# Last layer of a two-layer decoder: TensorE subtracts the softmax row maximum, one exponential per unit, row sums from columns of ones

### Which function is being tuned?

```python
s = jnp.einsum('bthd,bshd->bhts', q, k) * scale
s = jnp.where(mask, s, NEG)
a = jax.nn.softmax(s, axis=-1)
o1 = jnp.einsum('bhts,bshd->bthd', a, v1)
o2 = jnp.einsum('bhts,bshd->bthd', a, v2)
...
attn1 = causal_attn_pair(q1, k1, v1, v2, mask, scale)
attn2 = causal_attn_pair(q2, k2, v1, v2, mask, scale)
...
attn_freq = f1 - lambda_full * f2
...
attn = attn * jax.lax.rsqrt(jnp.mean(attn * attn, axis=-1, keepdims=True) + EPS) * rms_weight
```

### What does the change do?

TensorE adds the negated row maximum, as an fp32r product of the identity with the maxima broadcast over 64 columns, to the scores in their bank (`take_max`, last in each iteration). ScalarE then takes one exponential of 128 x 512 per unit, with no bias and no sum, where it took eight of 128 x 64. Each head pair's value block gets a column of ones beside each 16 value columns (34 columns wide for 32), so the value product gives the row sums too. The output banks are now assigned by `m` (half of the heads) and not by `c` (128 tokens), and VectorE scales in four pieces per block for two. The copies of transposed exponentials, three of eight on VectorE before, are all on ScalarE. VectorE's row maximum is first in its iteration, where it followed `scale` and `rms_end`.

```diff
 SUB = 2 * H1
+VW = 2 * D1 + 1
...
-                ("yg", [P, 2, TC, DIM]), ("v_bd", [P, 2, TC, 2, H1, 32]),
+                ("yg", [P, 2, TC, DIM]), ("v_bd", [P, 2, TC, 2, H1, 2 * VW]),
...
-                ("nmx", [P, 2, USUB]), ("rs", [P, 2, TC, SUB]), ("rin", [P, TC, SUB]), ("ss", [P, 2 * H1]), ("ssr", [P, 2 * H1]),
+                ("nmx", [P, 2, USUB], f32r), ("rin", [P, 2, SUB // 2]), ("ss", [P, 2 * H1]), ("ssr", [P, 2 * H1]),
@@ -1909,6 +1910,11 @@
         zero_c = T["zero_c"]
         chain = Chain(pool, S["p_chain"], 0, 0)
         pool.memset(v_bd[:, :, :, :, :, :], 0.0).then_inc(A["s_set"], 1)
+        pool.wait_ge(A["s_set"], A_SET + 4)
+        for o in range(2):
+            at = VW * o + 2 * D1
+            pool.memset(v_bd[SEQ * o:SEQ * o + SEQ, :, :, :, :, at:at + 1], 1.0).then_inc(A["s_set"], 1)
+            pool.wait_ge(A["s_set"], A_SET + 5 + o)
         power(1, 0)
         for t in range(-1, NBLK + 3):
             for u in range(NUNIT):
@@ -2001,6 +2007,13 @@
                              k_bd[:, g % 2, :, :].rearrange("p a b -> p (a b)"),
                              start=False, stop=True, skip_group_check=True).then_inc(S["s_done"], 1)
 
+        def take_max(g):
+
+            pe.wait_ge(S["mx_ready"], g + 1)
+            nc.tensor.matmul(p_s[g % 2][:, :], ident_r[:, :],
+                             nmx[:, g % 2, :].unsqueeze(2).broadcast_to([P, USUB, SEQ]),
+                             start=False, stop=True, skip_group_check=True).then_inc(S["sub_done"], 1)
+
         def turn_exp(g):
             pe.wait_ge(S["p_exp"], g + 1)
             wait(pe, S[f"e_read{g % 2}"], g // 2)
@@ -2016,19 +2029,19 @@
             pe.wait_ge(S[f"e_read{g % 2}"], g // 2 + 1)
             if u == 0:
                 pe.wait_ge(S["a_read"], PA["val", b] + 1)
-            if u % 4 == 0:
-                wait(pe, S["os_ready"], 2 * (b - 1) + c + 1)
+            if u % 2 == 0:
+                wait(pe, S["os_ready"], 4 * b + 2 * c + m - 1)
             for q in range(4):
-                h = 4 * (2 * m + hf) + q
+                h, at = 4 * (2 * m + hf) + q, 2 * VW * (4 * hf + q)
                 for s in range(2):
                     rows = slice(SEQ * s, SEQ * s + SEQ)
-                    mm = nc.tensor.matmul(p_o[c][rows, h * 32:h * 32 + 32],
+                    mm = nc.tensor.matmul(p_o[m][rows, at:at + 2 * VW],
                                           et[:, g % 2, q * P + SEQ * s:q * P + SEQ * s + SEQ],
                                           v_bd[:, b % 2, c, s, h, :], start=True, stop=True)
             mm.then_inc(S["pv_done"], 1)
 
         def mix(b):
-            pe.wait_ge(S["d_ready"], 2 * (b + 1))
+            pe.wait_ge(S["d_ready"], 4 * (b + 1))
             done = tenant("b", "circ", b)
             for c in range(TC):
                 mm = nc.tensor.matmul(p_b[:, c * DIM:c * DIM + DIM], circ[:, :], d[:, c, :],
@@ -2072,6 +2085,7 @@
             mm.then_inc(done, 1)
 
         pe.wait_ge(A["d_const"], 16 * (A_CONST + NCONST))
+        pe.wait_ge(S["idr_ready"], 1)
         for t in range(-1, NBLK + 3):
             for u in range(NUNIT):
                 g = NUNIT * t + u
@@ -2098,9 +2112,13 @@
                         val(t + 1)
                     if 2 <= u < 6:
                         qk(t + 1, u - 2)
+                if units(g + 1):
+                    take_max(g + 1)
 
     def scalar_constants(act):
         def constants(r):
+            if r == 27:
+                nc.scalar.activation(ident_r[:, :], ident[:, :], ACT.Copy).then_inc(S["idr_ready"], 1)
             if r == 29:
                 act.wait_ge(A["time_chain"], 8 + 2)
                 nc.scalar.activation(lam_s[:, 2:4], lam_s[:, 0:2], ACT.Exp).then_inc(A["keep_exp"], 1)
@@ -2108,18 +2126,10 @@
 
     def scalar(act):
         def exps(g):
-            b, u = g // NUNIT, g % NUNIT
-            c, m, hf = UT[u]
-            act.wait_ge(S["mx_ready"], g + 1)
+            act.wait_ge(S["sub_done"], g + 1)
             wait(act, S["e_done"], g - 1)
-            if u % 4 == 0:
-                wait(act, S["os_ready"], 2 * (b - 2) + c + 1)
-            for j in range(USUB):
-                at = USUB * (2 * m + hf) + j
-                ins = nc.scalar.activation(ex[:, g % 2, j, :], p_s[g % 2][:, j * SEQ:j * SEQ + SEQ], ACT.Exp,
-                                           bias=nmx[:, g % 2, j:j + 1],
-                                           accum_out=rs[:, b % 2, c, at:at + 1])
-            ins.then_inc(S["p_exp"], 1)
+            nc.scalar.activation(ex[:, g % 2, :, :].rearrange("p a b -> p (a b)"), p_s[g % 2][:, :],
+                                 ACT.Exp).then_inc(S["p_exp"], 1)
 
         def apply(n, b, src, dst, ready):
             act.wait_ge(RSTD[n][0], RSTD[n][1] + b + 1)
@@ -2148,12 +2158,12 @@
 
             act.wait_ge(S["a_done"], PA["val", b] + 1)
             wait(act, S["pv_done"], NUNIT * (b - 1))
-            act.wait_ge(A["s_set"], A_SET + 4)
+            act.wait_ge(A["s_set"], A_SET + 6)
             pm = p_a[:, :].rearrange("p (c h e) -> p c h e", c=TC, e=16)
             for s in range(2):
                 for o in range(2):
                     ins = nc.scalar.activation(
-                        v_bd[SEQ * o:SEQ * o + SEQ, b % 2, :, s, :, 16 * o:16 * o + 16],
+                        v_bd[SEQ * o:SEQ * o + SEQ, b % 2, :, s, :, VW * o:VW * o + 2 * D1],
                         pm[SEQ * s:SEQ * s + SEQ, :, :, :], ACT.Copy)
             ins.then_inc(S["a_read"], 1)
 
@@ -2182,7 +2192,7 @@
                 g = NUNIT * t + u
                 if units(g):
                     exps(g)
-                if units(g - 2) and u not in (0, 2, 6):
+                if units(g - 2):
                     copy_exp(g - 2)
                 if u == 0 and blocks(t - 2):
                     at_copy(t - 2)
@@ -2299,30 +2309,27 @@
 
         def row_max(g):
             dve.wait_ge(S["s_done"], g + 1)
-            wait(dve, S["p_exp"], g - 1)
+            wait(dve, S["sub_done"], g - 1)
             p = p_s[g % 2][:, :].rearrange("p (a b) -> p a b", b=SEQ)
             nc.vector.tensor_reduce(nmx[:, g % 2, :], p, AX.X, ALU.max, negate=True
                                     ).then_inc(S["mx_ready"], 1)
 
-        def copy_exp(g):
-            dve.wait_ge(S["e_done"], g + 1)
-            wait(dve, S["pv_done"], g - 1)
-            nc.vector.tensor_copy(et[:, g % 2, :], p_e[g % 2][:, :]).then_inc(S["e_read0"], 1)
-
-        def scale(b, c):
-
-            dve.wait_ge(S["pv_done"], NUNIT * b + 4 * c + 4)
-            ch(nc.vector.reciprocal(rin[:, c, :], rs[:, b % 2, c, :]))
-            ch(nc.vector.tensor_scalar(rin[:, c, 1:SUB:2], rin[:, c, 1:SUB:2], neg_lam[:, 0:1], None,
-                                       ALU.mult))
-            o4 = osc[:, c, :].rearrange("p (h e) -> p h e", e=16)
-            nc.vector.tensor_tensor(o4, p_o[c][:, :].rearrange("p (h e) -> p h e", e=16),
-                                    rin[:, c, :].unsqueeze(2).broadcast_to([P, SUB, 16]), ALU.mult
+        def scale(b, c, m):
+
+            at = 4 * b + 2 * c + m
+            dve.wait_ge(S["pv_done"], 2 * at + 2)
+            acc = p_o[m][:, 0:SUB // 2 * VW].rearrange("p (h e) -> p h e", e=VW)
+            ch(nc.vector.reciprocal(rin[:, m, :].unsqueeze(2), acc[:, :, 2 * D1:VW]))
+            ch(nc.vector.tensor_scalar(rin[:, m, 1:SUB // 2:2], rin[:, m, 1:SUB // 2:2], neg_lam[:, 0:1],
+                                       None, ALU.mult))
+            o4 = osc[:, c, m * P * 2:m * P * 2 + 2 * P].rearrange("p (h e) -> p h e", e=16)
+            nc.vector.tensor_tensor(o4, acc[:, :, 0:2 * D1],
+                                    rin[:, m, :].unsqueeze(2).broadcast_to([P, SUB // 2, 16]), ALU.mult
                                     ).then_inc(S["os_ready"], 1)
-            dve.wait_ge(S["os_ready"], 2 * b + c + 1)
+            dve.wait_ge(S["os_ready"], at + 1)
             wait(dve, S["b_done"], PB["circ", b - 1] + 1 if b else 0)
-            nc.vector.tensor_tensor(d[:, c, :].rearrange("p (h e) -> p h e", e=16),
-                                    o4[:, 0:SUB:2, :], o4[:, 1:SUB:2, :], ALU.add
+            nc.vector.tensor_tensor(d[:, c, m * P:m * P + P].rearrange("p (h e) -> p h e", e=16),
+                                    o4[:, 0:SUB // 2:2, :], o4[:, 1:SUB // 2:2, :], ALU.add
                                     ).then_inc(S["d_ready"], 1)
 
         def rms(b):
@@ -2394,16 +2401,14 @@
         for t in range(-1, NBLK + 3):
             for u in range(NUNIT):
                 g = NUNIT * t + u
-                if units(g - 2) and u in (0, 2, 6):
-                    copy_exp(g - 2)
-                if u == 3 and blocks(t - 1):
-                    scale(t - 1, 1)
+                if units(g + 1):
+                    row_max(g + 1)
+                if u in (1, 3) and blocks(t - 1):
+                    scale(t - 1, 1, u // 2)
                 if u == 7 and blocks(t - 1):
                     rms_end(t - 1)
```

(14 more changed lines are left out.)

### What did one profiled run look like?

One profiled execution on the slowest core, in us unless ns is written; L12 is line 12 of the kernel. 1 busy time (PEld: TensorE's weight loads), 2 busy tenths in 40 slices (PEclk: granted clock), 3 DMA queues, 4 the chain that ended last, 5 costly groups with the idle time before them and its releaser, 6 DMA issues.

```text
span 1355.9 us, 25392 instructions
## 1 busy us (share of the span) xinstructions
PE 1122.7 (83%) x8338; PEld 960.4 (71%) x8338; DVE 918.3 (68%) x2195; ACT 567.1 (42%) x1998; POOL 539.5 (40%) x575
## 2 busy tenths in 40 slices
PE   6999999889899998966686999997588887788753
PEld 6898898888888888855575888885356655555532
DVE  5757778687877778687763557654367688787753
ACT  5533343333433242413242333332187776667631
POOL 1112222333424343343330556667134455563564
PEclk9999999999999999976897999998699898898876
DMA  5410010101010100106564777766200000000000
GB/s 169 133 65 23 1 41 1 61 14 56 18 49 22 39 27 19 47 30 190 157 198 146 144 143 116 116 113 84 70 17 9 24 17 24 16 17 9 16 24 16
DMA packets 72663, 84.13 MB, mean 62 GB/s; under 512 B 11720, under 2 KB 62632, under 8 KB 72408
## 3 DMA queue, kind: packets, MB, share of 16 engines
q1 hardware_dynamic: 55608, 60.74, 15.1%
q0 software_dynamic: 14592, 19.41, 8.5%
q10 hardware_dynamic: 2336, 2.36, 0.5%
HBM read 49.90 MB, written 32.58 MB: 61 GB/s over the span
## 4 chain that ended last, share of the span: by engine, by line
PE 38%; DVE 28%; DMA 12%; issue 9%; ACT 6%; POOL 5%; SPq 2%; DVEq 0%; POOLq 0%; ACTq 0%
PE bank L514 4%; PE bank L1987 4%; PE bank L515 4%; PE bank L516 4%; DMA yt<-y_sb,xe 3%; DMA xs<-xg,slot 3%; PE bank L575 3%; PE bank L1501 3%; DMA x_sh<-y_sb,xe 2%; PE bank L2000 2%; DVE at_lo L924 2%; DVE k_st L2295 2%; ACT ex L2119 2%; DMA xe<-xs 1%; PE bank L563 1%
## 5 line engine op out<-in xcount | busy, mean ns | idle before, releaser
L741 ACT ACTIVATE qk<-bank,b_col 128x256 f32<-128x256 f32 x256 | 107.1, 471 | 220.4 <-PE bank L516 218.0
L2119 ACT ACTIVATE ex<-bank,nmx 128x64 f32<-128x64 f32 x512 | 153.9, 353 | 70.8 <-DVE nmx L2304 63.8
L414 POOL TENSOR_TENSOR probs<-shifted,rowinv 64x512 f32<-64x512 f32 x64 | 71.0, 1109 | 276.4 <-DVE rowinv L912 209.7
L514 PE MATMUL bank<-xt_hi,w_hi 128*128 128x256 f32 x512 | 153.9, 301 | 5.3 <-DVE w_lo L876 4.9
L515 PE MATMUL bank<-xt_lo,w_hi 128*128 128x256 f32 x512 | 147.6, 288 | 0.0
L516 PE MATMUL bank<-xt_hi,w_lo 128*128 128x256 f32 x512 | 147.1, 287 | 0.0
L1885 POOL TENSOR_TENSOR k_bd<-k_st,bd_mask 128x512 f32<-128x512 f32 x64 | 69.7, 1094 | 153.0 <-PE bank L2000 136.2
L2119 ACT ACTIVATION_READ_ACCUMULATOR ex<-bank,nmx 128x1 f32 x512 | 123.0, 247 | 0.0
L757 ACT ACTIVATE at_hi<-bank,b_col 128x256 fp32r<-128x256 f32 x128 | 53.7, 471 | 134.2 <-PE bank L575 134.2
L1557 ACT ACTIVATE act_e<-bank 128x176 f32<-128x176 f32 x112 | 35.5, 317 | 173.4 <-PE bank L1447 173.4
L514 PEld LDWEIGHTS bank<-xt_hi,w_hi 128*128 128x128 f32 x512 | 101.2, 198 | 6.4 <-issue 4.5
(11 more groups left out here) (300 smaller groups left out, 3256.5 us busy)
## 6 DMA issues: line engine op xcount, KB each, us to landing
xe<-xs SPq DMA_DIRECT2D x80, 136.0 KB
e_stage<-w_up SPq DMA_DIRECT2D x18, 352.0 KB
terms<-w_qkv SPq DMA_DIRECT2D x12, 512.0 KB, 4.8
down<-w_down SPq DMA_DIRECT2D x16, 176.0 KB
xs<-zero SPq DMA_DIRECT2D x17, 136.0 KB, 2.5
yt<-zero ACTq DMA_DIRECT2D x1, 2176.0 KB, 8.3
xin<-x SPq DMA_DIRECT2D x8, 256.0 KB, 3.1
terms<-w_o SPq DMA_DIRECT2D x4, 512.0 KB, 4.8
```

The lines of the kernel that those rows point to most:

```text
L414: pool.tensor_tensor(probs[r, :, SEQ * s:SEQ * s + SEQ], expd[r, :, :], rowinv[r, :].unsqueeze(2).broadcast_to([SEQ, TC * GH, SEQ]), ALU.m ...
L514: nc.tensor.matmul(out, l_hi, r_hi, start=start, stop=False, skip_group_check=True)
L741: ins = nc.scalar.activation(qk[:, par, hh, o, :], p_proj[hh % 2][:, o * TOK:o * TOK + TOK], ACT.Identity, bias=b_col[:, o, h:h + 1])
L2119: ins = nc.scalar.activation(ex[:, g % 2, j, :], p_s[g % 2][:, j * SEQ:j * SEQ + SEQ], ACT.Exp, bias=nmx[:, g % 2, j:j + 1], accum_out=rs[ ...
```

### What were the times without the change?

| what | value |
|---|---|
| time, median of 3 (lowest to highest) | 1359.13 us (1353.56 to 1360.8) |
| span of the profiled execution | 1355.9 us |
| busy over the whole span: PE, DVE, ACT, POOL | 83%, 68%, 42%, 40% |
| exponentials of layer 1, first and last start | 984.5 and 1298.8 us |
| exponentials and accumulator reads, all 512 of each | 153.9 and 123.0 us busy |
| row maxima (DVE), all 64 | 683 ns each |
| 1140 to 1180 us: PE, DVE, ACT, POOL busy | 31.60, 34.15, 25.55, 22.52 of 40 us |
| the same stretch: granted TensorE clock | 0.93 |

### What was expected?

No single engine was taken as full; TensorE, with most work, stood in waits. Per block 3.1 - 1.8 - 0.5 = about 0.8 us, some 6 for eight, plus 5 for filling and draining: 1359 - 11 = 1348; predicted 1347, 8 in 10 within 1328 to 1364.

### Faster or slower?

Change in run time: -2.9%.

| | before | changed |
|---|---|---|
| time, median (lowest to highest), us | 1359.97 (1353.56 to 1361.43) | 1316.82 (1315.29 to 1321.15) |
| ratio to before, 95% interval | | 0.9708, 0.9669 to 0.9746 |
| span of the profiled execution, us | 1355.9 | 1314.2 |
| first to last row maximum of layer 1, us | 983.8 to 1291.6: 307.8 | 978.5 to 1252.6: 274.1 |

The change is worth 2.9%, some 40 us by the ratio. I forecast 1347 us, and at best 1328.

What follows compares the result with a forecast made beforehand.

Steps and rivals of the forecast that it cites:

- Where the kernel waits: Middle of layer 1: no engine full; TensorE waits per block for exponentials (0.79, 2.35 us) and VectorE's scaled attention (2.02 us).
- The size of the exponential waits: TensorE in layer 1: with the maximum first, both waits for exponentials, 3.1 us per block, should go.
- The wait for the scaled attention: TensorE's 2.02 us wait per block: the maximum ahead of VectorE's attention scaling lengthens it by up to 0.7 us.
- VectorE's scaling in four pieces: VectorE per block: about 1.6 us more, from small operations that hardly shrink (635 ns for 16 columns); three copies (2.1 us) go.
- The product on TensorE: One added fp32r product of 512 columns per unit: about 0.22 us each in a pipelined list, 1.8 us per block.
- Filling and draining the pipeline: Where a unit's chain of maximum, exponentials and transposes is exposed: perhaps 5 us more gain.
- The clock: TensorE in layer 1: the prediction had no term for its clock.
- My term for the idle time: TensorE's waits per block: 3.1 us less for exponentials, against 0.5 us more in the net for VectorE.
- My rival for the other side: TensorE waits in order for maximum, then exponential; late VectorE (u = 3 to 7): 1.5 us more idle per block, 1368 us; slower 0.16.

### Why was the prediction wrong?

The kernel went from 1359.97 to 1316.82 us, 0.9708 (0.9669 to 0.9746). I had forecast 11 us of gain, and some 40 came. The main cause of what was measured is a chain at the end of each block of layer 1: VectorE scaled the attention, then the outputs, and only then took the row maximum; eight exponentials of together 2.33 us followed, and TensorE stood still for them up to 3.8 us and ran at half clock after that. The change breaks this chain twice, by taking the maximum first and by making the exponential 0.60 us long. The order and the rest of the change are each worth more than half of the gain by themselves: moving only the two lines of the row maximum, with all eight exponentials kept, took the old kernel to 1333.37 us (0.9807, 26 us); the whole change with the maximum left late took 1338.17 us (0.9828, 23 us). The times in this part come from several batches of runs, in which the old kernel took 1353.20 to 1360.04 us, so the ratio is what compares them.

Point by point, over the stretch from the first to the last row maximum, which went from 307.8 to 274.1 us:

- *Where the kernel waits* was right. I named the two waits for exponentials and the one for the scaled attention, and said that the other time saved on ScalarE buys nothing. ScalarE lost 104 us of work and the stretch 34 us.
- *The size of the exponential waits*: taken from one block as 3.1 us, 25 us over eight. They went from 30.8 to 1.8 us. The block that I read was a mild one, a miss of 4 us.
- *The wait for the scaled attention*: I had it grow by up to 0.7 us per block, since the maximum stands ahead of it. It fell, from 9.3 to 1.8 us in all. This was a wrong sign. What I left out is that VectorE's instructions there were slow for another reason: four 64x128 additions took 3.65 us in the block that I read, while GpSimd ran its own wide operations, and 1.24 us in the changed kernel. With GpSimd's operations alone moved one iteration later in the old kernel, this wait fell to 1.2 us. The change moved the two apart without meaning to, which was luck.
- *VectorE's scaling in four pieces*: I put 1.6 us per block more on it, from a small operation of 635 ns. That was itself a stretched one: the same operation took 235 to 944 ns in the old kernel, and its half in the changed one 231 to 957 ns. The three copies taken off VectorE were worth nothing by themselves (1360.21 us, ratio 1.0000).
- *The product on TensorE*: 0.22 us per unit forecast; issued twice, it added 0.24 us of TensorE time each. Right as a size. Whether it costs its full length, 1.8 us per block, is not settled: issued twice, it made the stretch 9.2 us longer for 14.7 us of work, and with the product left out the kernel was slower, 1329.36 us (0.9821), as other waits grew.
- *Filling and draining the pipeline*, 5 us forecast: behind the last row maximum the kernel became 2.7 us shorter. The filling lies in the stretch and was not parted from the rest.
- *The clock* was missing from the sum, and that is the step that failed most. The rows that I showed had it: the mask product at 0.59 us behind the wait of 2.35 us, and 0.38 us elsewhere. TensorE was busy 248.3 us before and 243.7 us after with 63 products more; at 0.24 us each (15.1 us) the rest of its list ran in 228.6 us, 19.7 us less (an estimate from these rows), at a mean clock of 1.00 where it had been 0.91.

The account for the stretch: 29.1 us less idle time, 15.1 us more for the product, 19.7 us less for the same list at full clock, together 33.7 us less. For the same three I had some 21 us (25 less for the exponentials, 4 more for VectorE), 14 us and nothing. My term for the idle time was 8 us too small, in part by the wrong sign of the attention's wait; the clock is the larger miss.

These terms are no independent gains. Idle matmuls in the old kernel's gaps raised its clock to 0.98, and the time fell by only 0.4% (1353.49 us, 0.9959). In this kernel a quicker TensorE may only come sooner to the same wait, but the idle matmuls also delayed the work behind them. Where the changes took the wait away, the idle time and the half clock went together.

My rival for the other side, that TensorE is bound to VectorE by an in-order wait for the maximum, is real as a wait. It shows when the maximum is put back late in the changed kernel: 13.9 us of waits for the maximum over the stretch, and 1338.17 us, still faster than before. With the maximum first it costs 0.7 us.

The new arithmetic was not needed for most of this. The old kernel with two changes of order, the maximum first and GpSimd's work after the norm of y one iteration later, took 1324.61 us (0.9752, 0.9694 to 0.9810), which these runs do not tell from the changed kernel. In the changed kernel, though, the short exponential has its share: with eight exponentials for the one, even without sums and bias, it took 1334.98 us (0.9813, 14 us of the gain lost).

What stays open: how much of the 19.7 us of clock would be gained by itself, as one filling of the old kernel's gaps raised the clock but delayed the work behind it, and the other did not hold the clock up (0.94). Open too is whether the product itself helps to keep the clock up: without it the clock was 0.95, and 0.94 with GpSimd's work later as well. Also open is why kernels in which this stretch was shorter did not end earlier; with a copy moved from VectorE to ScalarE and the attention scaled ahead of the maximum, that stretch was 4.6 us shorter, 269.5 us, and the time 1318.30 us. Where the stretch begins scatters by up to 18 us between traces, which can hide that much. No version is shown to beat the changed kernel.

### What carries over to other kernels?

When one engine waits at the same place in every block, follow the chain back before costing what is to be made shorter: in the old kernel the place of a 0.7 us row maximum in VectorE's list was worth 26 us, the copies taken off VectorE nothing. Parts that break the same chain do not add up, so change each by itself and all together. Add to each TensorE wait that ends on a half-clock stretch the extra length of the matmuls behind it; a row with the same shape at both lengths gives it. And look for an instruction that takes several times its median: here it pointed to another engine, whose work could simply be moved.

### What did the runs show of the hardware?

- VectorE's addition of two SBUF tensors (64x128) took 282 to 1318 ns, median 286, and the long ones stood beside GpSimd's 128x512 operations of 1.26 to 1.39 us. The multiplication of the attention (128x512) took 0.69 us in the changed kernel and mostly 1.46 us, up to 1.64, in the kernel before. Moved by one iteration, GpSimd's work released the additions (mean 485 to 346 ns). The Trainium skill, in "SBUF — State Buffer", section "SBUF: two separate sides", says that VectorE and GpSimd share a port pair which whoever starts first holds for the whole instruction, for operations of VectorE with two SBUF inputs too when GpSimd reads SBUF; these rows agree, with additions stretched to the length of one GpSimd operation. The other way round, GpSimd's multiplication took up to 1.82 us beside VectorE's of the attention (0.69 us), against 1.27 us.
- A bias and an accumulator read on each small exponential more than doubled its time: eight of 128x64 took 2.33 us per unit with both and 1.04 us with neither, one of 128x512 took 0.60 us. No run has only one of the two.
- TensorE's clock fell to its lower level after waits of 0.79 and 2.02 us whose ends lay 3.3 us apart (four transposes in 1.11 us at 1174.73 us), and in the changed kernel with the maximum late after waits of 1.77 and 2.21 us with 0.66 us of work between them. It does not always: in another block of the kernel before, after waits of 0.78 and 2.02 us just as far apart, the same transposes took 0.66 us (at 1131.16 us), and the clock fell only in the wait of 3.64 us that followed. It did not fall in the changed kernel after waits of 1.79, 1.48 and 1.44 us with some 10 us of work between one and the next.
- Twice a kernel got slower for a lighter or better packed list of TensorE: without the subtracting product (1329.36 us), and with two of its waits taken away by a change of order (1334.92 us), against 1316.82 us. Both times VectorE's additions beside GpSimd's work had grown, to 465 and 535 ns from 332, and with them TensorE's wait for the scaled attention.
